# A gated attention stage: two lanes in turn, or one sequence of 32 items

**Profile.** One profiled execution on the slowest core, in us unless ns is written; L12 is line 12 of the kernel. 1 busy time (PEld: TensorE's weight loads), 2 busy tenths in 40 slices (PEclk: granted clock), 3 DMA queues, 4 the chain that ended last, 5 costly groups with the idle time before them and its releaser, 6 DMA issues. The chain is left out here.

```text
span 2353.7 us, 40749 instructions
## 1 busy us (share of the span) xinstructions
PE 1939.4 (82%) x12992; PEld 1320.9 (56%) x12996; DVE 1512.3 (64%) x4034; ACT 1024.9 (44%) x2637; POOL 938.0 (40%) x1405
## 2 busy tenths in 40 slices
PE   5998569999578943999999886766997899999955
PEld 2554347888466522665675554554565565656544
DVE  5674757777488987666667657767774464554650
ACT  2564345555343322447447455322343545454621
POOL 3451245666341300554445442113564243342534
PEclk7899669999889965999999997988999999999967
DMA  1000610111220000000000000000000000000042
GB/s 40 2 1 1 283 57 15 22 19 21 42 125 1 1 1 0 1 1 0 0 0 1 1 1 1 1 0 1 1 2 6 1 1 0 0 0 0 0 138 75
DMA packets 34639, 50.81 MB, mean 22 GB/s; under 512 B 3289, under 2 KB 29017, under 8 KB 33856
## 3 DMA queue, kind: packets, MB, share of 16 engines
q1 hardware_dynamic: 26352, 40.73, 5.0%
q0 software_dynamic: 8144, 8.27, 2.0%
HBM read 39.00 MB, written 10.06 MB: 21 GB/s over the span
## 5 line engine op out<-in xcount | busy, mean ns | idle before, releaser
L3282 ACT ACTIVATE l3x_lane_p<-l3x_lane_s,l3x_lane_nmax 128x192 f32<-128x192 f32 (+1 forms) x256 | 118.9, 472 | 111.7 <-DVE l3x_lane_nmax L3340 111.7
L3129 POOL TENSOR_TENSOR l3x_lane_pc<-l3x_lane_p,l3x_lane_rec 128x128 f32<-128x128 f32 x128 | 51.1, 399 | 245.9 <-DVE l3x_lane_rec L3347 244.6
L337 POOL TENSOR_TENSOR l2a_lane_p<-l2a_lane_p,l2a_lane_weight 128x512 f32<-128x512 f32 (+1 forms) x128 | 105.8, 826 | 108.3 <-DVE l2a_lane_weight L673 105.2
L573 ACT ACTIVATE l2a_lane_p<-l2a_lane_r,l2a_lane_nmax 128x128 f32<-128x128 f32 (+1 forms) x256 | 105.8, 429 | 43.4 <-DVE l2a_lane_nmax L661 43.4
L1153 DVE TENSOR_REDUCE l0a_nmax<-l0a_first 128x2 f32<-128x512 f32 x128 | 82.4, 687 | 39.8 <-PE l0a_first L943 37.8
L435 PE MATMUL l2a_lane_r<-l2a_lane_kbd,l2a_lane_q 128*128 128x256 f32 (+1 forms) x256 | 107.6, 506 | 0.0
L3130 POOL TENSOR_TENSOR l3x_lane_p<-l3x_lane_p,l3x_lane_rec 128x512 f32<-128x512 f32 (+1 forms) x128 | 105.7, 826 | 0.0
L3340 DVE TENSOR_REDUCE l3x_lane_nmax<-l3x_lane_s 128x2 f32<-128x640 f32 (+1 forms) x128 | 87.8, 687 | 24.0 <-PE l3x_lane_s L3193 23.4
L3189 PE MATMUL l3x_lane_s<-l3x_lane_k,l3x_lane_q 64*128 64x320 f32 (+1 forms) x512 | 89.9, 428 | 10.3 <-ACT l3x_lane_p L3282 8.5
L943 PE MATMUL l0a_first<-l0a_km,l0a_q 32*128 32x512 f32 x256 | 94.2, 739 | 0.8 <-DVE l0a_nmax L1153 0.8
L393 PE MATMUL l2a_lane_r<-l2a_lane_xnT,L_attn_weights 128*128 128x256 f32 x384 | 91.9, 395 | 0.0
(11 more groups left out here) (805 smaller groups left out, 5734.1 us busy)
## 6 DMA issues: line engine op xcount, KB each, us to landing
L_ffn_weights<-L_ffn SPq DMA_DIRECT2D x1, 13435.0 KB, 36.0
l3f_w<-L_ffn_W SPq DMA_DIRECT2D x16, 256.0 KB, 6.0
L_attn_weights<-L_attn SPq DMA_DIRECT2D x1, 2449.0 KB, 12.0
L_xattn_weights<-L_xattn SPq DMA_DIRECT2D x1, 2114.0 KB, 18.2
L_ffn_weights<-L_ffn SPq DMA_DIRECT2D x16, 128.0 KB, 3.7
l0f_rows<-l0f_act SPq DMA_DIRECT2D x1, 1056.0 KB, 5.5
l0f_rowv<-L_ffn SPq DMA_DIRECT2D x1, 1024.0 KB, 4.6
l0f_acc<-sb_x SPq DMA_DIRECT2D x1, 1024.0 KB, 5.4
```

What stands on the lines that cost most here:

```text
L337: pool.tensor_tensor(P[:, :, 0:n], P[:, :, 0:n], by[:, i % self.PR, :].unsqueeze(2).to_broadcast([128, 2, n]), ALU.mult).then_inc(self.p_d ...
L573: e = act.activation(self.P[m][:, hh, 0:n], R.bank(k)[:, hh * S:hh * S + n], ACT.Exp, bias=self.nmax[:, m, hh:hh + 1], accum_out=self.sums ...
L3282: e = act.activation(self.P[m][:, hh, :, :].rearrange("p t k -> p (t k)")[:, 0:n], self.scores[:, hh * 512:hh * 512 + n], ACT.Exp, bias=se ...
```

**Starting point.**

| what | value |
|---|---|
| median of 3 runs | 2357.04 us (2350.61 to 2359.57) |
| profiled execution, its own time | 2355.59 us |
| span of its trace | 2353.7 us, 40749 instructions |
| granted TensorE clock, mean over the span | 0.899 of full |
| PE busy | 1939.4 us (82%) |
| DVE (VectorE) busy | 1512.3 us (64%) |
| ACT (ScalarE) busy | 1024.9 us (44%) |
| POOL (GpSimd) busy | 938.0 us (40%) |

**Task.**

```python
x = x + _L2_ffn_ref(_layernorm(x, axis=-1), Wg, Wq, Wk, Wv, Wo)

def _L2_ffn_ref(token_inputs, Wg, Wq, Wk, Wv, Wo):   # B=8, N=256, D=128
    C, H = 128, 16                                   # half of the tokens; 16 heads of 8
    gate = sigmoid((token_inputs @ Wg)[..., 0])
    _, idx = top_k(gate, C)
    attn_in = take_along_axis(token_inputs, idx[..., None], axis=1)
    q, k, v = (attn_in @ W for W in (Wq, Wk, Wv))    # each split into 16 heads of 8
    attn = softmax(q @ k.T / sqrt(8))                # per head, 128 x 128
    o = (attn @ v) @ Wo
    out = zeros_like(token_inputs)
    return out.at[idx].set(o * gate_sel[..., None])
```

**Patch.** The class of the lane and the hardware loop are gone. One unrolled sequence of steps takes the place of both: step `s` scores item `s` of 32 (4 per batch), subtracts the maximum of item `s-1`, turns item `s-3` and takes its exponential. In the same steps, the norm of the batch three ahead, the gates and ranks of the batch two ahead, and the gather, q, k, v and masked keys of the next batch are made, and the sums, output projection and scatter of batches that have been scored are done. GpSimd masks all four key groups and adds the 1 to the gates; ScalarE copies `v`. The turn by TensorE comes before the exponential, so ScalarE's exponential reads the turned scores from PSUM and writes `PT`, and the separate copy is gone. There are three score banks, one bank `across` for the turns, and four for the rest.

```diff
-class L2_ffn_lane:
...
 def L2_ffn(nc, g, wts):
+    C, HI, NI, SR, d = S // 2, 4, H // 4, 3, D // H
+    N = B * NI
...
+    scores = [st.ps(f"s{i}") for i in range(SR)]
+    across = st.ps("across")
+    front, middle, after, end = st.ps("front"), st.ps("middle"), st.ps("after"), st.ps("end")
+    nrm = [Norm(Lane(st, n, 2), x) for n in range(2)]
...
+    q_sb = [st.sb(f"q{i}", [128, C]) for i in range(2)]
+    kbd = [st.sb(f"kbd{i}", [128, H, C]) for i in range(2)]
+    v_sb = [st.sb(f"v{i}", [C, 4, 160]) for i in range(3)]
+    less = [st.sb(f"less{i}", [128, HI, C]) for i in range(4)]
+    top = [st.sb(f"top{i}", [128, HI]) for i in range(4)]
+    PT = [st.sb(f"pt{i}", [C, NI, HI, C]) for i in range(2)]
...
+    STEPS = range(-3 * NI, N + 9)
...
+            def lone_keys(b, h):
+                if h == 0:
+                    pool.wait_ge(k_done, b + 1)
+                    if b >= 2:
+                        pool.wait_ge(scored, NI * (b - 1))
+                pool.tensor_tensor(kbd[b % 2][:, HI * h:HI * h + HI, :],
+                                   k_sb[:, :].unsqueeze(1).to_broadcast([128, HI, C]),
+                                   w("kmask")[:, HI * h:HI * h + HI].unsqueeze(2).to_broadcast([128, HI, C]),
+                                   ALU.mult).then_inc(kbd_done, 1)
...
+            for s in STEPS:
+                b, i = divmod(s, NI)
+                if i == 0 and real(b + 3):
+                    nrm[(b + 3) % 2].pool(pool, (b + 3) // 2)
+                if i == 1 and real(b + 2):
+                    pool.wait_ge(gate_exp, b + 3)
+                    pool.tensor_scalar(gates[:, :], gates[:, :], 1.0, None, ALU.add).then_inc(gate_one, 1)
+                if real(b + 1):
+                    for h in ((), (0,), (1, 2), (3,))[i]:
+                        lone_keys(b + 1, h)
...
         @block.tensor
+            for s in STEPS:
+                b, i = divmod(s, NI)
+                if 0 <= s < N:
+                    if i == 0:
+                        pe.wait_ge(q_done, b + 1)
+                    pe.wait_ge(kbd_done, s + 1)
+                    if s >= SR:
+                        pe.wait_ge(lessened, s - SR + 1)
+                    pe.matmul(scores[s % SR][:, :], q_sb[b % 2][:, :], kbd[b % 2][:, i * HI:i * HI + HI, :],
+                              start=True, stop=True).then_inc(scored, 1)
+                j = s - 3
+                if 0 <= j < N:
+                    pe.wait_ge(lessened, j + 1)
+                    if j >= 1:
+                        pe.wait_ge(exped, j)
+                    for m in range(HI):
+                        mm = pe.transpose(across[:, m * C:m * C + C], less[j % 4][:, m, :], ident[:, :])
+                    mm.then_inc(turned, 1)
+                if i == 0 and real(b + 2):
+                    c = b + 2
+                    nrm[c % 2].wait(pe, c // 2)
+                    if c >= 1:
+                        pe.wait_ge(gate_exp, c)
+                    for t in range(QT):
+                        mm = pe.transpose(front[:, t * 128:t * 128 + 128], nrm[c % 2].xn[:, t, :], ident[:, :])
+                    mm.then_inc(xt_filled, 1)
+                if i == 0 and real(b + 1):
+                    c = b + 1
+                    pe.wait_ge(sel_done, QT * c + QT)
+                    if c >= 1:
+                        pe.wait_ge(q_done, c)
+                        pe.wait_ge(k_done, c)
+                        pe.wait_ge(v_done, c)
+                    for t in range(QT):
+                        pe.matmul(middle[:, 0:C], nrm[c % 2].xn[:, t, :], sel[:, t, :], start=(t == 0),
+                                  stop=(t == QT - 1))
+                    for t in range(QT):
+                        mm = pe.transpose(middle[:, C + t * 128:C + t * 128 + 128], sel[:, t, :], ident[:, :])
+                    mm.then_inc(pick_filled, 1)
+                if i == 0 and real(b - 2):
+                    p = b - 2
+                    if p >= 1:
+                        pe.wait_ge(added, QT * p)
+                    for n in range(NI):
+                        for m in range(HI):
+                            mm = pe.matmul(end[32 * n:32 * n + 32, 0:C], v_sb[p % 3][:, n, 32 * m:32 * m + 32],
+                                           PT[p % 2][:, n, m, :], start=(m == 0), stop=(m == HI - 1),
+                                           tile_position=(0, 32 * n))
+                    mm.then_inc(weighed, 1)
+                if i == 1 and real(b + 2):
+                    pe.wait_ge(xt_done, b + 3)
+                    pe.matmul(front[:, 0:S], w("gate"), xnT[:, :], start=True, stop=True).then_inc(gate_filled, 1)
+                if i == 1 and real(b + 1):
+                    pe.wait_ge(pick_done, b + 2)
+                    pe.wait_ge(selT_done, b + 2)
+                    for n, key in enumerate("qk"):
+                        pe.matmul(middle[:, n * C:(n + 1) * C], w(key), picked[:, :], start=True, stop=True)
+                    pe.matmul(middle[:, 2 * C:2 * C + D], picked[:, :], w("v"), start=True, stop=True)\
+                        .then_inc(qkv_filled, 1)
+                if i == 2 and real(b - 2):
+                    pe.wait_ge(ot_done, b - 1)
+                    pe.matmul(after[:, 0:D], OT[:, :], w("o"), start=True, stop=True).then_inc(o_filled, 1)
+                if i == 3 and real(b - 2):
+                    p = b - 2
+                    pe.wait_ge(o_done, p + 1)
+                    for t in range(QT):
+                        mm = pe.matmul(end[:, t * D:t * D + D], selT[p % 4][:, t * 128:t * 128 + 128], o_sb[:, :],
+                                       start=True, stop=True)
+                    mm.then_inc(back_filled, 1)
+                if i == 3 and real(b - 1):
+                    p = b - 1
+                    pe.wait_ge(exped, NI * b)
+                    for n in range(NI):
+                        for m in range(HI):
+                            mm = pe.matmul(after[32 * n:32 * n + 32, 0:C], w("ones")[:, 32 * m:32 * m + 32],
+                                           PT[p % 2][:, n, m, :], start=(m == 0), stop=(m == HI - 1),
+                                           tile_position=(0, 32 * n))
+                    mm.then_inc(counted, 1)
...
         @block.scalar
+            for s in STEPS:
+                b, i = divmod(s, NI)
+                j = s - 3
+                if 0 <= j < N:
+                    bj, ij = divmod(j, NI)
+                    act.wait_ge(turned, j + 1)
+                    if bj >= 2:
+                        act.wait_ge(weighed, bj - 1)
+                    act.activation(PT[bj % 2][:, ij, :, :], across[:, :].rearrange("p (m q) -> p m q", m=HI), ACT.Exp)\
+                        .then_inc(exped, 1)
...
         @block.vector
+            for s in STEPS:
+                b, i = divmod(s, NI)
+                c = b + 2
+                if i == 0 and real(b - 2):
+                    p = b - 2
+                    v.wait_ge(counted, p + 1)
+                    v.reciprocal(over[:, :], after[:, 0:C]).then_inc(over_done, 1)
+                if i == 0 and real(b - 3):
+                    p = b - 3
+                    v.wait_ge(back_filled, p + 1)
+                    for t in range(QT):
+                        v.scalar_tensor_tensor(x[:, QT * p + t, :], end[:, t * D:t * D + D], own[p % 5][:, t:t + 1],
+                                               x[:, QT * p + t, :], ALU.mult, ALU.add).then_inc(added, 1)
+                if i == 2 and real(c):
+                    v.wait_ge(gate_one, c + 1)
+                    v.reciprocal(gates[:, :], gates[:, :]).then_inc(gate_done, 1)
+                if i == 3 and real(c):
+                    v.wait_ge(own_done, c + 1)
+                    for t in range(QT):
+                        v.tensor_scalar(junk[:, QT + t, :], gates[:, :], own[c % 5][:, t:t + 1], 0.0, ALU.is_gt, ALU.add,
+                                        accum_out=over_it[:, t:t + 1])
+                        e = v.scalar_tensor_tensor(junk[:, 2 * QT + t, :], gates[:, :], own[c % 5][:, t:t + 1],
+                                                   w("before")[:, t * S:t * S + S], ALU.is_equal, ALU.mult,
+                                                   accum_out=equal[:, t:t + 1])
+                    e.then_inc(ranked, 1)
+                if 0 <= s < N:
+                    v.wait_ge(scored, s + 1)
+                    v.tensor_reduce(top[s % 4][:, :], scores[s % SR][:, :].rearrange("p (h k) -> p h k", h=HI), AX.X,
+                                    ALU.max).then_inc(topped, 1)
+                if i == 3 and real(c):
+                    v.wait_ge(ranked, c + 1)
+                    v.tensor_tensor(rank[:, :], over_it[:, :], equal[:, :], ALU.add).then_inc(rank_done, 1)
+                j = s - 1
+                if 0 <= j < N:
+                    v.wait_ge(topped, j + 1)
+                    if j >= 4:
+                        v.wait_ge(turned, j - 3)
```

(101 more changed lines are left out.)

249 lines of the change are left out of this document (11 added, 238 removed).

**After the run.** New time over old: 0.9845, so faster.

| what | before | after |
|---|---|---|
| median of 4 runs each | 2356.18 us | 2318.86 us (2311.48 to 2321.63) |
| ratio of the two | | 0.9845, 95% interval 0.9825 to 0.9865 |
| profiled execution, its own time | 2355.59 us | 2311.48 us |
| span of its trace | 2353.7 us | 2309.7 us |
| start of the stage in the trace | 1447.1 us | 1435.7 us |

A forecast was written before the change was run, and what follows sets the result against it. TensorE, at 14.7 us per batch, was taken as the limit. Prologue 17 + 8 x 15.75 - 6 for lighter batches + drain 12 gave a 149 us stage, 28 less than 176.9; kernel 2329 us, range 2315 to 2344.

The forecast's parts named there:

- Overlap removes the wait in phase: In the stage, ranking, gather and key masking of later batches run beside the items; TensorE had waited 35.2 us for selection matrices.
- VectorE's work per batch falls to about 12.7 us: VectorE drops from 15.7 us per batch by masked keys (2.45), the gates' addition and the copy of v (about 0.3 each).
- slower gate arithmetic: A risk on VectorE: longer masking on GpSimd may slow its gate arithmetic and take back part of the gain; no size given.
- GpSimd's masking: GpSimd gets four maskings per batch, 4 x 1.5 = 6.0 us, and the gates' addition, far below the limit.
- TensorE becomes the limit at 14.7 us per batch: TensorE's work per batch stays at 29.49 / 2 = 14.7 us, above VectorE's 12.7, so it limits the batch.
- 15.5 to 16 us per batch, 120 us for eight: Batch period with gaps from TensorE-VectorE handoffs; the sum takes 8 x 15.75 us, less 6 for lighter first and last batches.
- a clock below full: A risk: TensorE's clock may stay below full and stretch its 14.7 us per batch; no size given.
- Prologue 17 us: The stage's start stays near 17 to 19 us, since the first batch has nothing to hide behind; 17 in the sum.
- Drain 12 us: At the stage's end, draining the last batches costs some 12 us.
- The way to the other side, every step a full round trip of 4.8 us: In-order waits make 32 steps of 4.8 us, stage 183 us, kernel 2363; slower by over 0.5% had chance 0.05.
- The whole kernel: The kernel was predicted at 2329 us, with the stage 28 us less than 176.9.

**Why the prediction was right in its number, and where a step missed.**

The kernel's median of 2318.86 us lies in the forecast's range of 2315 to 2344; the forecast itself, 2329, is 10 us high. The stage, forecast at 28 us less, became 30.8 us shorter. That the stage's number fits so well is luck: two misses of about 10 us cancel, and a third step, which engine is the limit, was wrong.

The main cause of the 30.8 us is that the preparation of later batches (ranks, gather, masks) runs beside the items of the current one, which lets both busy engines work nine tenths of the time; and with that overlap, work taken off VectorE counts, which it doesn't without it. With the sequence of steps alone TensorE waits 19.5 us for selection matrices instead of 35.2, and the stage is 13.7 us shorter; without it the other parts of the change bring nothing (179.4 for 179.1). The stage's times, one trace each, show both. "Turn first" is TensorE's turn ahead of the exponential; "work moved" is VectorE's maskings and its copy of v given to GpSimd and ScalarE, and in the sequence the gates' addition too:

| stage, us | exponential first, nothing moved | turn first, nothing moved | exponential first, work moved | turn first, work moved |
|---|---|---|---|---|
| two lanes in phase | 179.1 (before) | 176.4 | not tried | 179.4 |
| one sequence of steps | 165.4 | 163.3 | 152.1 | 148.3 (the change) |

The sequence alone takes 13.7 us off (179.1 to 165.4). Moving VectorE's work takes another 13.3 us off in the sequence (165.4 to 152.1), and adds 3.0 us in the lanes (176.4 to 179.4), where VectorE only waits instead: 33.6 us, for scores held up by maskings that GpSimd makes in a row. Part of what the moved work brings in the sequence is TensorE's clock and not VectorE's time. With the work put back on VectorE the weighted values of four batches took 3.7 to 4.0 us instead of 2.46, an estimated 5.4 us of the 15.0 that this kernel lost (148.3 to 163.3); in the pair of 13.3 us it is an estimated 2.4.

The early turn is worth 2 to 4 us in all three pairs, about what an unchanged stage differs by between traces (up to 3.0 us). In two pairs it comes back in each unit of work: 43.12 to 42.45 us per loop iteration in the lanes, 15.27 to 14.75 us per batch in the sequence with the work moved. In the third (165.4 to 163.3) the batches ran at different clocks, and its size isn't shown.

Point by point:

- **Overlap removes the wait in phase.** Right. Before, TensorE waited 35.2 us for selection matrices, and 17.0 us after, most of that in the prologue and the first batches; a batch in the middle waits 1.0 us.
- **VectorE's work per batch falls to about 12.7 us.** Nearly right: 13.11 us are measured. Two operations became slower where VectorE works beside GpSimd: one of the two small gate products takes 1.11 us where it took 0.29, and the norm's rows take 0.92 us where they took 0.60. The prediction named the slower gate arithmetic as a risk and gave it no time. These two add 1.1 us, more than the 0.4 by which the step missed; one thing against them is that the maskings took 2.8 us per batch in a loop iteration and not the 2.45 that was taken off. GpSimd's masking was put at 1.5 us and takes 1.05, since VectorE no longer masks at the same time.
- **TensorE becomes the limit at 14.7 us per batch.** This step missed. TensorE is busy for 13.35 us of 14.75, and a kernel that left out 24 of the row-sum instructions per batch still took 14.32 us for a batch that took 14.32 with them, both at full clock. The time that TensorE gained became idle time: 2.8 to 3.1 us before each gather from the fourth on, where it was 1.0 to 1.3. The period is a loop of two halves: 4.85 us in which VectorE ends up waiting 1.5 us for TensorE (gather, turn of the selection, weighted values, next score), and 9.9 us in which VectorE runs on to the next selection matrix. VectorE holds two thirds of it. So its work counts: put back, it made a batch 2.5 us longer, of which 1.1 us is VectorE's busy time and 1.4 us a longer wait for the score behind weighted values that ran at a lower clock.
- **15.5 to 16 us per batch, 120 us for eight.** Too high. A batch takes 14.75 us, and from the first score to the end of the last it is 109 us (1453.7 to 1562.9): 8 us less for the shorter batches, and 3 less since the first and last ones are lighter than assumed (the first intervals between gathers are 10.4, 13.3 and 13.1 us). The prediction took TensorE's 14.7 us from the old loop at a granted clock of 0.86; the new loop holds 1.00, and the same instructions are busy for 13.35. It named a clock below full as a risk; the clock rose instead.
- **Prologue 17 us.** Right: 18.0 us to the first score.
- **Drain 12 us.** Too low: 21 us from the last score to the next stage (1563.0 to 1584.05), in which TensorE is busy for 14.5 us at full clock, with the row sums and weighted values of the last two batches, and VectorE for 5.8. This miss and the one on the batches' 120 us have opposite signs and nearly the same size, about 9 to 11 us, so the sum of 149 us met the measured 148.3 only by luck. (Counted as the prediction did, to the last addition to `x`, it is 147.0.)
- **The way to the other side, every step a full round trip of 4.8 us.** It didn't happen: a batch of four steps takes 14.75 us, 3.7 per step. The 4.8 us was worked out from no measured row.
- **The early turn.** The prediction's sum has no term for it; it brought 3.8 us (152.1 to 148.3).
- **The whole kernel.** The forecast carried the stage's 28 us over to the kernel. The medians differ by 37.3 us, 6.5 more than the stage's 30.8.

What stays open: how much of the 30.8 us is the clock's alone. The stage's mean rose from 0.85 to 0.91, but no kernel changed the clock and nothing else. The sequence also replaces a hardware loop by unrolled steps and divides PSUM and the buffers otherwise; no kernel changed these alone, though no wait in the two-lane kernel's profile is for its loop. And the medians don't follow the stage closely. They fell by 37.3 us for a stage 30.8 shorter, but for the sequence alone, the sequence with VectorE's work put back and the one with the exponential first, each against the kernel before on the same chip, by 10.6, 11.4 and 23.7 us, 3 to 4 less than their stages' 13.7, 15.8 and 27.0. The part of the trace ahead of the stage differs by up to 13.9 us between traces though its code is the same.

**What to carry to other kernels.**

Two lanes of the same program, interleaved step by step, are in the same phase, so an engine that both need for a serial part leaves the others idle; staggering the batches, in one unrolled sequence, let ranking hide behind items and was worth 13.7 us of 179. Moving work off the busiest engine is worth nothing (here it cost 3.0 us) while the schedule makes that engine wait anyway, and 13.3 us once it doesn't; so look for waits before counting busy time. In a loop where engines hand over, find which work stands in each half: shortening work that stands beside the other engine's half brings nothing, and can even cost when the clock falls behind the idle time that it leaves (151.2 us for 148.3).

**What the runs showed of the hardware.**

- **Fewer matmuls made the loop slower.** With three quarters of the row sums left out, TensorE stood still for 2.8 to 3.1 us before each gather from the fourth on, instead of 1.0 to 1.3. In the batch that began at 1509.24 us its granted clock was at 0.50, the 1.2 GHz level, in the two-microsecond window that began 1.8 us after it had resumed. The 32 instructions of the weighted values took 3.97 us for 2.46, and the batch 16.26 us for 14.75. The idle stretch alone doesn't tell it: in the batch before, 2.99 us without work was followed by a clock of 1.00 and weighted values of 2.46 us. With the sequence alone TensorE stood still for 1.97 us before each of four gathers, and the weighted values behind them took 3.85, 2.46, 2.46 and 3.44 us. By the Trainium skill ("TensorE: Matmul & The Clock Gate", Part 1) the array's clock follows how busy the engine has been recently, with 1.2 and 2.4 GHz as its levels; the trace agrees, with 0.50 and 1.00 as the granted clock of stretches of this batch.
- **Masking on GpSimd depends on VectorE's masking.** A masking took 1.48 us on GpSimd while VectorE did the same to its half, and 1.04 us when GpSimd masked alone, in the lanes as in the sequence. (In the sequence with VectorE's work put back 1.48 is the median, of 1.04 to 2.21.) In the other direction one gate product of VectorE (two SBUF operands) took 1.11 us beside GpSimd's masking and 0.29 otherwise, as in the sequence with VectorE's work put back, where GpSimd is done by then. The timeline of the changed kernel shows it:

```profile
1506.26 4.08 POOL L2799 TENSOR_TENSOR l2f_kbd<-l2f_k,L_ffn_weights 128x512 f32<-128x512 f32 x4
```

```profile
1509.14 0.31 DVE L2996 SCALAR_TENSOR_TENSOR l2f_junk<-l2f_gates,sb_ident 128x128 f32<-128x128 f32 x1
1509.38 1.11 DVE L2996 SCALAR_TENSOR_TENSOR l2f_junk<-l2f_gates,sb_ident 128x128 f32<-128x128 f32 x1
1510.54 0.48 DVE L2972 TENSOR_SCALAR_CACHE_REDUCE l2f_junk<-l2f_gates,l2f_own 128x256 f32<-128x256 f32 x1
```

The second product begins at 1509.38 us and ends at 1510.49, just after the last masking (1510.34), as if it had been held until then; the first began at 1509.14, near the end of the third masking, and is hardly slowed. That it is held is inferred from these times; no run took the masking alone away, or moved it and nothing else. The Trainium skill ("GPSIMD Engine Reference", Specifications) has GpSimd share its SBUF interface with VectorE, with contention where VectorE reads two SBUF inputs or runs in a performance mode that uses two ports. The trace agrees: VectorE's maxima, which read scores in PSUM, keep their time beside the maskings (0.63 to 0.69 us). The norm's rows, which read one tensor, were slowed as well, 0.92 us for 0.60, beside GpSimd's addition to the gates; whether that is the second case no run shows.
